# An out-of-range index for the padding places of sorted edge gathers, with a silent bounds check

### Which function is being tuned?

```python
for _ in range(LAYERS):          # LAYERS = 2
    h = jax.ops.segment_sum(adj_val[:, None] * h[adj_col], adj_row, num_segments=N)
    acc = acc + h
graph_item_embs = acc / (LAYERS + 1)
```

### Which lines change?

Inversion of the 14 bits of the column index before the sort (the low 11 bits and the high 3 each by an exclusive or in the second slot of an instruction that was there), and again behind it: an edge's index comes back unchanged, and a place without an edge comes out as 16383 where it came out as 0. The gathers of both layers get a bounds check at 12,500 that skips an index beyond it without an error. A skipped place leaves the buffer as it was, so the gather buffers are cleared once at the start (one more memset on GpSimd, of 2,048 words in each partition).

```diff
+SKIP = (1 << COLBITS) - 1
...
-        gath = view(RING * W * D, [RING, W, D], F32)
+        gath_w = view(RING * W * D, [RING * W * D], F32)
+        gath = gath_w.rearrange("p (h w d) -> p h w d", h=RING, w=W)
...
-            for v in (idx_s, row_s, val_s, acc):
+            for v in (idx_s, row_s, val_s, gath_w, acc):
                 pool.memset(v, 0.0 if v is not idx_s else 0).then_inc(s_clear, 1)
...
                             pool.indirect_dma_start(
                                 out=gath[:, h, u, :], out_offset=None, in_=table[:, :],
                                 in_offset=bass.IndirectOffsetOnAxis(ap=iring[:, n:n + 1], axis=0),
+                                bounds_check=N - 1, oob_is_err=False,
                             ).then_inc(s_g[h], 16)
...
-        CONSTS, CLEARED = 12, 4
+        CONSTS, CLEARED = 12, 5
...
-                link(dve.tensor_scalar(t0[e, 0:c], pk[e, 0:c], (1 << LO) - 1, None, ALU.bitwise_and))
-                link(dve.tensor_scalar(t1[e, 0:c], pk[e, 0:c], LO, None, ALU.arith_shift_right))
+                link(dve.tensor_scalar(t0[e, 0:c], pk[e, 0:c], (1 << LO) - 1, (1 << LO) - 1, ALU.bitwise_and,
+                                       ALU.bitwise_xor))
+                link(dve.tensor_scalar(t1[e, 0:c], pk[e, 0:c], LO, (1 << (COLBITS - LO)) - 1, ALU.arith_shift_right,
+                                       ALU.bitwise_xor))
...
-                link(dve.tensor_scalar(idx_s[:, at], word, (1 << COLBITS) - 1, None, ALU.bitwise_and))
+                link(dve.tensor_scalar(idx_s[:, at], word, SKIP, SKIP, ALU.bitwise_and, ALU.bitwise_xor))
```

### What did one profiled run look like?

The page is one execution under the profiler, slowest core; times in us unless marked ns, Lnnn a source line. Parts: engine busy times, 40 slices in busy tenths (PEclk is TensorE's granted clock), DMA queues, the critical chain, the costliest instruction groups (busy, mean ns, idle before and its releaser), DMA issues.

```text
span 5027.2 us, 87419 instructions
## 1 busy us (share of the span) xinstructions
PE 3412.2 (68%) x19743; PEld 2676.2 (53%) x19743; DVE 3593.2 (71%) x10495; ACT 1639.8 (33%) x5217; POOL 3244.1 (65%) x3335
## 2 busy tenths in 40 slices
PE   3748995799839996555456556555555655386888
PEld 2536764577627775555355555555555555243544
DVE  8999998999889995555566566656555555464665
ACT  1646984599609991000000000000000000454544
POOL 2653775377717776777477777767777777576550
PEclk9988998899969997777677777767776777798989
DMA  0001213022311224322532422252224224689883
GB/s 17 0 8 25 49 49 35 22 51 51 47 14 47 52 51 50 101 52 52 93 96 52 51 51 52 52 48 52 52 52 49 52 53 49 86 81 117 124 121 143
DMA packets 162607, 289.16 MB, mean 58 GB/s; under 512 B 55443, under 2 KB 106095, under 8 KB 157414
## 3 DMA queue, kind: packets, MB, share of 16 engines
q0 software_dynamic: 101888, 208.87, 27.9%
q1 hardware_dynamic: 60646, 79.56, 4.5%
HBM read 224.17 MB, written 64.05 MB: 57 GB/s over the span
## 4 chain that ended last, share of the span: by engine, by line
POOL 29%; PE 23%; issue 22%; DVE 12%; DMA 10%; DVEq 2%; POOLq 0%; ACT 0%; SPq 0%; ACTq 0%
POOL arena L466 27%; PE ps_app L966 9%; PE ps_val L946 4%; DMA scores<-arena 3%; DMA arena<-in_emb,iring 3%; POOL arena L483 3%; DMA arena<-h_rows,iring 3%; PE ps_idx L943 3%; DVE arena L539 2%; DVE arena L593 2%; PE ps_app L1003 2%; PE ps_rank L922 2%; DVE arena L632 1%; DVE arena L597 1%; DVE arena L590 1%
## 5 line engine op out<-in xcount | busy, mean ns | idle before, releaser
L966 PE MATMUL ps_app<-arena 128*128 128x128 f32 x11136 | 1843.0, 334 | 1093.9 <-DMA arena<-h_rows,iring 601.7
L966 PEld LDWEIGHTS ps_app<-arena 128*128 128x128 f32 x11136 | 1708.9, 242 | 1251.0 <-issue 804.8
L466 POOL DMA_INDIRECT arena<-in_emb,iring x1392 | 1368.1, 983 | 756.1 <-issue 402.5
L466 POOL DMA_INDIRECT arena<-h_rows,iring x1392 | 1320.6, 949 | 494.0 <-issue 412.6
L667 DVE TENSOR_TENSOR arena<-arena,ps_app 128x256 f32 x2784 | 1154.3, 415 | 486.5 <-PE ps_app L966 460.8
L632 DVE TENSOR_SCALAR arena<-iota_r,arena 128x256 f32<-128x256 f32 x2824 | 1172.8, 416 | 0.1
L1093 ACT ACTIVATE arena<-arena 125x128 bf16<-125x128 bf16 x3344 | 1072.3, 386 | 149.4 <-DVE arena L597 149.4
L1116 ACT ACTIVATE arena<-arena 128x128 f32 x70 | 20.6, 296 | 2381.1 <-ACTq L1109 2379.8
L946 PE MATMUL ps_val<-arena 125*128 125x368 bf16 (+2 forms) x3600 | 734.6, 313 | 0.0
L943 PE MATMUL ps_idx<-arena 125*128 125x368 bf16 (+2 forms) x2400 | 557.0, 314 | 79.2 <-ACT arena L1093 79.2
L483 POOL DMA_INDIRECT arena<-combined_rows,idx x400 | 387.9, 970 | 232.5 <-issue 116.4
(11 more groups left out here) (164 smaller groups left out, 2057.6 us busy)
## 6 DMA issues: line engine op xcount, KB each, us to landing
scores<-arena SPq DMA_DIRECT2D x32, 1280.0 KB, 7.5
arena<-in_emb,iring POOLq DMA_INDIRECT x1392
arena<-h_rows,iring POOLq DMA_INDIRECT x1392
scores<-arena SPq DMA_DIRECT2D x8, 1130.5 KB, 11.4
arena<-combined_rows,idx POOLq DMA_INDIRECT x400, 8.5
h_rows<-arena SPq DMA_DIRECT2D x1, 6272.0 KB, 23.6
combined_rows<-arena SPq DMA_DIRECT2D x7, 896.0 KB, 8.6
arena<-in_emb SPq DMA_DIRECT2D x6, 896.0 KB
```

The lines of the kernel that those rows point to most:

```text
L466: pool.indirect_dma_start(out=gath[:, h, u, :], out_offset=None, in_=table[:, :], in_offset=bass.IndirectOffsetOnAxis(ap=iring[:, n:n + 1] ...
L966: ins = pe.matmul(ps_app[n][:, u, r * P:r * P + P], hot[:, n, u, r * P:r * P + P], gath[:, h, u, :], start=True, stop=True)
```

### How long did it take before?

| what | value |
|---|---|
| median of 3 runs | 5064.67 us (5057.53 to 5065.0) |
| profiled execution: its span | 5027.2 us |
| GpSimd (POOL) busy | 3244.1 us (65%) |
| VectorE (DVE) busy | 3593.2 us (71%) |
| TensorE (PE) busy | 3412.2 us (68%) |
| chain that ended last: POOL, PE, issue, DVE, DMA | 29%, 23%, 22%, 12%, 10% |
| chain by line: POOL line 466 | 27% |
| software DMA queue (all the gathers) | 208.87 MB, 27.9% of 16 engines |
| layer 1 gathers, first to last start | 335.9 to 2450.6 us |
| layer 2 gathers, first to last start | 2494.2 to 4265.2 us |

### What was expected?

GpSimd's gathers were taken to set layer 2's pace, the sort often layer 1's. Removing slow chunk ends, about 35 us in layer 2 plus 10 to 15 us in layer 1, gave about 45 us less: 5020 us, range 4930 to 5110.

### Faster or slower?

Change in run time: +1.3%.

The kernel after takes 5129.21 us (median of four runs, 5122.78 to 5137.8) against 5064.84 us for the kernel before beside it (5057.53 to 5065.0): 64.4 us more, a ratio of 1.0129 with a 95% interval of 1.0113 to 1.0146. It is slower.

A forecast was written before the change was run, and what follows sets the result against it.

The forecast's parts named there:

- GpSimd's 1.26 us per tile stays if the check is free: Layer 2 gathers: GpSimd's time per gather, 949 ns descriptor making plus 0.3 us issue, was to stay unchanged.
- The strongest case that the forecast named for a slower kernel: Check costs 50 ns per gather, half of layer 1's charged: 100 us less 45, 5120 us; chance of slower 0.26.
- the slow row: Chunk ends: padding reads of row 0 answer slowly; removal saves about 35 us in layer 2, 10-15 us in layer 1.
- Skipped places spare no descriptor making: Gathers: the forecast said skipped places may spare descriptor making, up to 16% of 949 ns, and counted on little.

### Why was the prediction wrong?

The forecast was 5020 us, 45 us faster; the kernel became 64 us slower, at 5129.21 us. The step that failed is "GpSimd's 1.26 us per tile stays if the check is free" (a tile is one gather of 128 rows): the sum put the check at nothing, without a reason, and it was not free. A tile took 1.30 us in layer 2 of the kernel after.

**The main cause: the bounds check is paid in every gather.** It made each gather's descriptor making 53 ns longer in the median, 944 to 997 ns, in all 2,784 gathers, whether or not an index was out of range. 53 ns times 2,784 is 148 us, and GpSimd makes the gathers one after the other. The check put in alone, with nothing to skip, made the kernel 150 us slower (5181.26 against 5031.3 us), and the trace found it in the two gather stages, 86 us in layer 1 and 64 us in layer 2. The register move that came with the check was not the cost: with the bound loaded once, the moves were gone and the gathers still took 997 ns. The Trainium skill says, in "DMA: Bandwidth & Descriptors", section "SWDGE vs HWDGE vs iDMA", that the descriptors of a DMA issued from GpSimd are computed by software on a GpSimd core. The traces are in keeping with that: the same transfers cost 53 ns more of GpSimd's time when only the check was added. They do not show what GpSimd does in those 53 ns.

**The strongest case that the forecast named for a slower kernel had the right mechanism and a size too small.** It named the check's price in every gather at 50 ns, near the 53 measured, but charged layer 1 by half, since the sort sets the pace there in part, and so came to 100 us for the check and to 5120 us in all. That this lies within 9 us of the measured time is luck: the check cost about 150 us and not 100, and the slow row that was got rid of was worth about 75 us and not 45, so that two sizes that were too small nearly cancelled. Layer 1 paid in full: its gathers got 89.6 us busier with the check alone (1368.1 to 1457.7 us), and the stage 85.8 us longer. GpSimd did wait for indices in layer 1, 353.7 us before and 358.1 us with the check. Of the 353.7 us, 251 us were three waits in which VectorE and TensorE rank the next chunk's edges before any further index is handed out; with the check these lasted 252 us and came later. They moved along with the work and took up nothing of it; they were not slack. Between them, but for three waits of 22 us at the ends of chunks, GpSimd and not the sort set the pace: nearly all its gathers followed one another 0.3 us apart.

**The slow row was right, and mis-sized.** At the ends of the four chunks the tiles hold nothing but padding, and all of it read row 0. The forecast had these reads as the cause of the slow chunk ends, worth about 35 us in layer 2 and 10 to 15 us in layer 1. With the padding spread over 128 rows and no check, the DMA share at a chunk end fell from 0.92 to 0.18 at the same bytes, and the kernel became 75 us faster (4956.06 us). Layer 2 gave 24 us, less than forecast: of the 38.7 us that GpSimd waited for indices there, 37 waits of the 0.3 us that lies between any two gathers are no loss, which leaves 28 us. Layer 1 gave 26 us, more than forecast. The forecast missed the end of each layer, where everything waits for the last padding tiles to land. From the last gather of layer 1 to the store of its result the trace showed 19.1 us before and 8.9 us with the rows spread, as the last gather's transfer on the chain of work fell from 10.92 to 2.50 us; behind layer 2 it fell from 10.53 to 2.48 us.

**Skipped places spare no descriptor making.** The forecast counted on little there, rightly. The kernel that checks, reads different rows for the padding and skips nothing had both gather stages as long as the kernel that checks and skips 28,176 places in each, within 4 us.

So the change bought a gain of about 75 us, which needed no check, at a price of about 150 us. The sum, 75 us slower, lies near what was measured for both parts together: 81 us with check and spread rows, 75 us with places skipped and the bound in a register, and 64 us for the change as it stands, beside another run of before.

### What carries over to other kernels?

When one engine makes the descriptors for thousands of small indirect DMAs, price any option on the DMA per instruction and multiply by the count, before looking at what it saves in bytes. The bytes were not the limit here; the address was, and giving the padding different valid rows cured that for three small VectorE instructions per chunk. (They take every place of value zero for padding: an edge whose own value were zero would have its index moved too, by up to 127 rows, and could leave the table.) And an engine's idle time is a cushion for added work only if what it waits for runs on at its own time; if that starts only after the engine's own earlier work, the wait moves along.

### What did the runs show of the hardware?

- A bounds check that skips cost 53 ns on a gather of 128 rows (944 to 997 ns), the same with no place out of range as with nearly all of them.
- Gathers whose places all name one 512-byte row kept the DMA engines busy to 0.81 to 0.92 at 41 to 44 GB/s; the same bytes from 128 rows took 0.18 at 51 GB/s. The tiles drawn from one row took 10 to 13 us to land at a chunk's end, against 2.5 us at the layers' ends with the rows spread and 2.1 to 2.9 us in layer 2 of the kernel after.
- The packets of the software queue stayed at 101,888 with 28,176 places skipped in each layer's gathers, and only their bytes fell, by 28.63 MB. That is 508 of the 512 bytes of each of the 56,352 skipped places, so a skipped place still moved 4 bytes.
- In layer 1 the gathers' mean rose by more than the median, by 64 ns with the check alone against 53; the gathers of up to 1.5 us all lie in the first three chunks, beside which the next chunk is sorted, while in the fourth, which has no sort beside it, none took over 1.12 us, with the check or without. What in the sort makes them longer stays open.
